# Attention scores as three fp32r products of rounded parts, from the second batch on

**Profile.** One profiled execution on the slowest core, in us unless ns is written; L12 is line 12 of the kernel. 1 busy time (PEld: TensorE's weight loads), 2 busy tenths in 40 slices (PEclk: granted clock), 3 DMA queues, 4 the chain that ended last, 5 costly groups with the idle time before them and its releaser, 6 DMA issues.

```text
span 1944.7 us, 22078 instructions
## 1 busy us (share of the span) xinstructions
PE 1804.2 (93%) x7392; PEld 1292.9 (66%) x7392; DVE 1303.1 (67%) x2643; ACT 993.0 (51%) x2030; POOL 693.8 (36%) x465
## 2 busy tenths in 40 slices
PE   8898978998989899999999999999999999999797
PEld 3343456776666776777767876677758877777576
DVE  7898867777677668778775587877865344434412
ACT  5565265666653446656643465665632354444221
POOL 4678233436463523333322223324312222222122
PEclk9998998998998999999998999999999999999899
DMA  8665553135373744233253633323333442332340
GB/s 306 258 238 205 227 189 129 66 142 188 110 297 123 267 173 152 103 146 133 101 217 141 222 109 146 130 103 146 149 154 135 168 151 87 130 130 87 130 173 22
DMA packets 37841, 305.64 MB, mean 157 GB/s; under 512 B 4560, under 2 KB 4944, under 8 KB 20064
## 3 DMA queue, kind: packets, MB, share of 16 engines
q1 hardware_dynamic: 35136, 285.31, 39.3%
q10 hardware_dynamic: 2592, 18.93, 2.6%
HBM read 229.77 MB, written 74.45 MB: 156 GB/s over the span
## 4 chain that ended last, share of the span: by engine, by line
PE 59%; DVE 15%; ACT 9%; POOL 6%; DVEq 5%; DMA 3%; issue 3%; ACTq 1%; POOLq 0%; SPq 0%
PE ps L1354 12%; PE ps L1356 12%; PE ps L1355 12%; PE ps L1399 7%; PE ps L1431 5%; POOL sh L537 3%; DVE qk L944 2%; PE ps L1335 2%; PE ps L1496 2%; PE ps L1346 2%; DMA ws<-in_wset 1%; DVE PrPT L968 1%; ACT signs L701 1%; DVE wkv L1053 1%; POOL w L547 1%
## 5 line engine op out<-in xcount | busy, mean ns | idle before, releaser
L1354 PE MATMUL ps<-xh,w 128*128 128x512 f32 x768 | 304.0, 396 | 6.5 <-ACT rc L855 2.7
L1356 PE MATMUL ps<-xh,w 128*128 128x512 f32 x768 | 299.5, 390 | 0.0
L1355 PE MATMUL ps<-xl,w 128*128 128x512 f32 x768 | 299.2, 390 | 0.0
L537 POOL TENSOR_TENSOR sh<-sh,rope 128x512 f32<-128x512 f32 x128 | 191.0, 1494 | 277.6 <-ACT sh L737 231.7
L1399 PE MATMUL ps<-qk 128*128 128x128 f32 (+3 forms) x512 | 177.9, 468 | 21.8 <-DVE qk L944 21.8
L701 ACT ACTIVATE signs<-tk,cand,sgn 128x512 bf16<-128x512 f32 x186 | 150.5, 814 | 87.6 <-DVE cand L999 73.6
L1431 PE MATMUL ps<-PrPT,Vg 128*128 128x512 f32 (+3 forms) x512 | 162.5, 462 | 29.4 <-ACT PrPT L750 26.7
L1354 PE MATMUL ps<-w,oh 128*128 128x512 f32 x448 | 185.4, 414 | 3.4 <-POOL ol L558 3.4
L553 POOL TENSOR_TENSOR ol<-of,oh 128x512 fp32r<-128x512 f32 x64 | 82.9, 1296 | 290.1 <-ACT oh L762 290.1
L746 ACT ACTIVATE PrPT<-ps,nmax 128x128 f32<-128x128 f32 (+3 forms) x256 | 132.6, 526 | 98.6 <-DVE nmax L960 97.7
L1355 PE MATMUL ps<-w,oh 128*128 128x512 f32 x448 | 179.1, 400 | 0.0
(11 more groups left out here) (188 smaller groups left out, 3663.9 us busy)
## 6 DMA issues: line engine op xcount, KB each, us to landing
w<-w_scratch SPq DMA_DIRECT2D x78, 2048.0 KB, 8.0
w_scratch<-w SPq DMA_DIRECT2D x18, 2048.0 KB, 10.3
ws<-in_wset SPq DMA_DIRECT2D x36, 512.0 KB, 5.6
kvr_scratch<-h SPq DMA_DIRECT2D x48, 256.0 KB, 4.7
w_scratch<-w ACTq DMA_DIRECT2D x6, 2048.0 KB, 7.5
wkv<-kvr_scratch SPq DMA_DIRECT2D x16, 768.0 KB, 4.4
qk<-in_wset ACTq DMA_DIRECT2D x10, 512.0 KB, 11.0
sim_scratch<-simst SPq DMA_DIRECT2D x4, 1024.0 KB, 8.8
```

The source lines that it names most:

```text
L537: tt(sh[:, a, :], sh[:, a, :], rope[:, 1, :], ALU.mult).then_inc(s_rs, 1)
L1354: mm(dst, ah, bh, start=start, stop=False, skip_group_check=True)
L1355: mm(dst, ah, bl, start=False, stop=False, skip_group_check=True)
L1356: ins = mm(dst, al, bh, start=False, stop=stop, skip_group_check=True)
```

**Old kernel.**

| | before |
|---|---|
| time, median of 3 runs (lowest to highest) | 1943.32 us (1943.07 to 1946.87) |
| the profiled execution | 1946.54 us, span 1944.7 us |
| TensorE busy, mean granted clock | 1804.2 us (93%), 0.969 |
| TensorE weight loads (overlap the products) | 1292.9 us (66%) |
| VectorE busy | 1303.1 us (67%) |
| ScalarE busy | 993.0 us (51%) |
| GpSimd busy | 693.8 us (36%) |
| share of the chain of waits that ended last: TensorE, VectorE, ScalarE, GpSimd | 59%, 15%, 9%, 6% |
| score products (L1399), busy, and idle time of TensorE before them | 177.9 us, 21.8 us, waiting for `qk` of L944 |
| weighing of the values (L1431), busy, and idle before | 162.5 us, 29.4 us, of it 26.7 waiting for L750 |
| one subtraction of 128x512 on GpSimd (L553) | 1296 ns |

**Computes.**

```python
q = (h @ wq + bq).reshape(b, s, H, HD).transpose(0, 2, 1, 3)
k = (h @ wk + bk).reshape(b, s, H, HD).transpose(0, 2, 1, 3)
v = (h @ wv + bv).reshape(b, s, H, HD).transpose(0, 2, 1, 3)
...
q = q * cos + _rotate_half(q) * sin
k = k * cos + _rotate_half(k) * sin
scores = jnp.einsum('bhqd,bhkd->bhqk', q, k) / math.sqrt(HD)
causal = jnp.tril(jnp.ones((s, s), bool))
scores = jnp.where(causal[None, None], scores, jnp.finfo(jnp.float32).min)
probs = jax.nn.softmax(scores.astype(jnp.float32), axis=-1).astype(q.dtype)
out = jnp.einsum('bhqk,bhkd->bhqd', probs, v)
```

**Patch.** From the second batch on, ScalarE casts the rotated query and key of each head to fp32r (`rotated_hi`), GpSimd subtracts the cast from the original (`rotated_lo`), and TensorE forms the scores as high x high, low x high and high x low (`split_scores`) into the same accumulators. The mask product stays. The first batch is as before. The new tile `qs` lies in the space of the weight staging tile `ws`, which the first batch alone uses.

```diff
@@ -189,6 +189,8 @@
         rinv = sb("rinv", [P, TC])
         lg = sb("lg", [P, 6, TC, E])
         r1 = sb("r1", [P, 6, TC])
+        with ExitStack() as late:
+            qs = sb("qs", [P, 2, 2, T], F32R, stack=late)
         ws = sb("ws", [P, 2, HALF])
         tk = sb("tk", [P, TC, T])
@@ -548,6 +552,11 @@
                        wh[:, slot, 2 * hf:2 * hf + 2, :].rearrange("p c n -> p (c n)"),
                        ALU.subtract).then_inc(s_split, 1)
 
+            def rotated_lo(G, hh):
+                for a in range(2):
+                    pool.wait_ge(s_qkh, 8 * (G - NG) + 2 * hh + a + 1)
+                    tt(qs[:, a, 1, :], qk[:, hh % 2, a, :], qs[:, a, 0, :], ALU.subtract).then_inc(s_qkl, 1)
+
             def head_lo(n, hh):
                 pool.wait_ge(s_Oh, n + 1)
                 tt(ol[:, hh, :], of[:, hh % 2, :], oh[:, hh, :], ALU.subtract).then_inc(s_Os, 1)
@@ -588,19 +597,27 @@
                     if b > 0 and g == 0:
                         root(("out", b - 1))
                     both_sines(0)
+                    if b > 0:
+                        rotated_lo(G, 0)
                     both_sines(1)
                     if more:
                         ev_products(4 * b + 4 + g)
                     if b == 0 and g > 0 and n0 - 1 not in AHEAD:
                         weight_lo(n0 - 1)
+                    if b > 0:
+                        rotated_lo(G, 1)
                     head_lo(4 * G, 0)
                     both_sines(2)
+                    if b > 0:
+                        rotated_lo(G, 2)
                     if more:
                         sum_products(4 * b + 4 + g)
                     if b == 0 and n0 not in AHEAD:
                         weight_lo(n0)
                     head_lo(4 * G + 1, 1)
                     both_sines(3)
+                    if b > 0:
+                        rotated_lo(G, 3)
                     if b == 0 and n0 + 1 not in AHEAD:
                         weight_lo(n0 + 1)
                     head_lo(4 * G + 2, 2)
@@ -736,6 +753,11 @@
                 if a == 0 or hh < 2:
                     ins = A(sh[64:128, a, :], ps[0:64, bank, :], ACT.Identity, bias=bias[0:64, :])
                 ins.then_inc(s_sh, 1)
+
+            def rotated_hi(G, hh, a):
+                act.wait_ge(s_rope, 8 * G + 2 * hh + a + 3)
+                act.wait_ge(s_S, 16 * G + 4 * hh)
+                nc.scalar.copy(qs[:, a, 0, :], qk[:, hh % 2, a, :]).then_inc(s_qkh, 1)
 
             def s_tile(t):
                 return [ps[:, SA, 0:P], ps[:, SA, P:3 * P], ps[:, SB, 0:3 * P], ps[:, SC, 0:4 * P]][t]
@@ -815,6 +837,9 @@
                     swapped(G, g, 0, 1)
                     if "keys" in at:
                         count(b + 1)
+                    if b > 0:
+                        rotated_hi(G, 0, 0)
+                        rotated_hi(G, 0, 1)
                     swapped(G, g, 1, 0)
                     swapped(G, g, 1, 1)
                     if "queries" in at:
@@ -826,6 +851,9 @@
                             count(b + 1)
                         if hh == 3 and "again" in at:
                             count(b + 1)
+                        if hh == 0 and b > 0:
+                            rotated_hi(G, 1, 0)
+                            rotated_hi(G, 1, 1)
                         if hh == 0:
                             for t in range(TC):
                                 act.wait_ge(s_V, 4 * G + 4 + t + 1)
@@ -840,6 +868,9 @@
                             swapped(G, g, hh + 1, 0)
                             swapped(G, g, hh + 1, 1)
                         pt_out(n)
+                        if b > 0 and 1 <= hh < 3:
+                            rotated_hi(G, hh + 1, 0)
+                            rotated_hi(G, hh + 1, 1)
                         if b == 0 and (g > 0 or hh > 0) and n0 + hh - 1 not in AHEAD:
                             weight_hi(n0 + hh - 1)
                         if f"weighed{hh}" in at:
@@ -1401,6 +1432,24 @@
                     mm(dst[:, t * P:(t + 1) * P], identr[:, :], causal[:, :], start=False, stop=True,
                        skip_group_check=True).then_inc(s_S, 1)
 
+            def split_scores(G, hh):
+                i = 8 * (G - NG) + 2 * hh
+                qh, ql, kh, kl = qs[:, 0, 0, :], qs[:, 0, 1, :], qs[:, 1, 0, :], qs[:, 1, 1, :]
+                dsts = [ps[:, SA, 0:P], ps[:, SA, P:3 * P], ps[:, SB, 0:3 * P], ps[:, SC, 0:4 * P]]
+                pe.wait_ge(s_qkh, i + 2)
+                for t, dst in enumerate(dsts):
+                    mm(dst, qh[:, t * P:(t + 1) * P], kh[:, 0:(t + 1) * P], start=t != 1, stop=False,
+                       skip_group_check=True)
+                    mm(dst[:, t * P:(t + 1) * P], identr[:, :], causal[:, :], start=False, stop=False,
+                       skip_group_check=True)
+                for a in range(2):
+                    pe.wait_ge(s_qkl, i + a + 1)
+                    for t, dst in enumerate(dsts):
+                        ins = mm(dst, (ql, qh)[a][:, t * P:(t + 1) * P], (kh, kl)[a][:, 0:(t + 1) * P], start=False,
+                                 stop=a == 1, skip_group_check=True)
+                        if a == 1:
+                            ins.then_inc(s_S, 1)
+
             def values(b, g):
                 G = b * NG + g
                 ready(b, g, 0)
@@ -1473,7 +1522,10 @@
                     project_qk(b, g, 1)
                     for hh in range(GH):
                         n = 4 * G + hh
-                        scores(n, hh)
+                        if b > 0:
+                            split_scores(G, hh)
+                        else:
+                            scores(n, hh)
                         if hh == 0:
                             values(b, g)
                         elif hh < 3:
```

More of the change, by code:

```diff
@@ L319, in decoder @@
         s_S = sem("S")
+        s_qkh = sem("qk_high")
+        s_qkl = sem("qk_low")
         s_nm = sem("nm")
```

**Predicted.** TensorE, busy for 93% of the span, was taken as the bound. Costs less savings made about 1.9 us per group, 15 us slower over eight groups; the last batch about 1 us faster: 14 us slower, 1957 us, range 1936 to 1973.

**Outcome.** Slower: a run takes 3.9% more time than it did.

The changed kernel takes 2020.15 us (median of 4 runs, 2015.89 to 2024.87), against 1943.19 us for the kernel before in the same comparison: a ratio of 1.0393, with a 95% interval from 1.0368 to 1.0417. It is 77 us slower. The forecast was 1957 us, with a range that ended at 1973.

What follows compares the result with a forecast made beforehand.

Steps and rivals of the forecast that it cites:

- the term for the subtractions: GpSimd, two subtractions per head at 1.3 us each: expected to reach TensorE in the second and third batch, without a cost in the sum.
- the casts: ScalarE, two per head at 0.62 us each: 1.15 us for head 0 and 1.24 for heads 2 and 3 per group.
- the later maxima: Head 2, second and third batch: no tile complete before the third product, so maxima and normalising come about 0.5 us later.
- the key's cast of 0.62 us: Heads 2 and 3, second and third batch: ScalarE's cast adds 0.62 us behind TensorE's existing wait for the rotated key.
- The wait of 1.29 us: Heads 2 and 3 before the change: TensorE's wait for the rotated key, taken as the base for the added cast.
- Head 0: Second and third batch: ScalarE's chain is full, so 1.24 us of casts ahead of the value copies cost 1.15 us.
- Head 1: Second and third batch: no added wait counted, only the 0.25 us saved on TensorE's scores.
- The saving on TensorE: Score products: 2.3 us per head in place of 2.55, 0.25 us saved per head, 12 us over 48 heads.
- The last batch: Less on ScalarE: heads 2 and 3 lose 0.35 us and win 0.25, heads 0 and 1 win 0.25; about 1 us faster.

**Why the prediction was wrong.**

The prediction had the direction and missed the size: 14 us slower was forecast, 77 measured.

**The main cause.** GpSimd's 96 subtractions, which make the low parts of query and key, read two tiles in SBUF, and an instruction of VectorE that also reads two there takes about 1 us longer in these traces when it begins just after one of them. The addition that finishes the rotated key takes 1.74 us in place of 0.69; a small step of the top-k search, where it met a subtraction, took 1.05 to 1.08 in place of 0.16. The subtractions also push back GpSimd's sine products, and where one of these then stood beside an instruction of the next batch's scan, that took 1.77 us in place of 0.74. TensorE waits for VectorE's results, directly and through ScalarE. With the subtractions alone, no casts, the kernel took 2006.65 us, 59.9 us above the same kernel without them (1946.75 us). With the subtractions replaced by memsets, which stand in the same places of GpSimd's order but read nothing, it took 1945.32 us. VectorE was busy for 1303.1 us before, 1362.7 with the subtractions alone and 1303.0 with the memsets, with 2,643 instructions each time. So what costs is mainly that GpSimd reads beside VectorE, and not that it is occupied. The memsets were shorter, though, 952 ns against a mean of 1367, so that a smaller part for the length alone is not excluded.

The Trainium skill, in "SBUF — State Buffer", section "Who interferes with whom", states this as a rule: an instruction of VectorE with two inputs in SBUF contends with an instruction of GpSimd that reads SBUF, and not with one that only writes it. By that rule the memsets cost VectorE's addition nothing, and the trace agrees: 0.69 us within 1.85 us of memsets. It also states that one with at most one SBUF input, outside the modes that use two ports, does not contend; the trace agrees, since VectorE's cosine product, which reads PSUM and one table, has a mean of 745 ns before and after, and none of its 128 took over 753.

**The step that failed** is the term for the subtractions. The prediction named them as added work of 1.3 us each on GpSimd and expected them to reach TensorE, but its sum has nothing for them: its costs are the casts and the later maxima. They measured 59.9 us. Behind this lies that it took VectorE's instructions as fixed, most plainly for heads 2 and 3, where it put "the key's cast of 0.62 us" behind an unchanged wait for the key. The wait of 1.29 us that it read there was that of two groups in eight, with an addition of 1.74 us in it, which already ran beside a GpSimd instruction; elsewhere the wait was 0.60 and 0.25 us and the addition usually took 0.69. After the change 22 of the 32 key additions in the second and third batch were stretched, against 8 before, and the wait is 1.94 us in 14 of 16 such heads.

The addition by itself isn't the whole of it. With the query's subtraction held back until the key's addition had ended, and no work removed, none of these 32 additions was stretched; the addition's mean over all 128 fell from 983 to 801 ns and the time by 14.5 us. The other 62 us stayed, as the subtractions then met other instructions of VectorE.

**Head 0.** Here 1.15 us was forecast, for two casts put ahead of the value copies. For the casts that was right: with the casts and no subtractions TensorE's wait for the copied probabilities rose from 0.17 to 1.28 us in most groups. In the changed kernel it was 2.60. The rest comes from VectorE, whose maxima for this head came 2 us later, through two instructions of about 1.05 us more each, the addition and one of the scan. What follows such a wait was not in the sum at all: in the group looked at, TensorE's granted clock was 0.66 and 0.50 until 3.7 us after it started again, so that the weighing took 3.64 us in place of 2.23.

**Head 1** was counted as a gain of 0.25 us. Its subtractions stood behind the products of the next batch's scan in GpSimd's order, and its scores took 3.53 us on average in place of 2.55. Moved ahead of them, they took 2.55, and the time fell by 8.9 us.

**The saving on TensorE** was mis-sized: 0.25 us a head was forecast, 0.08 measured (2.47 against 2.55 us). The high pass with the masks came out near the sum, 1.13 us, the two other passes at 0.67 each in place of about 0.6. (At the 0.24 us that it read for 512 columns, three passes over 1,280 columns make 1.80 us and not 1.75.) With the products alone the kernel was 3.6 us slower than before, where the forecast's terms for them, 12 us saved and 0.5 us a group for the later maxima, make 8 faster.

**The casts** were judged about rightly: the forecast's terms for them, 1.15 and 1.24 us in eight groups and 0.7 in the four of the last batch, make 22 us, and with the casts but no subtractions the kernel took 1963.35 us, 16.6 us above the products alone. That is close to the forecast time of 1957, which so came out nearly right for a kernel without the subtractions, in part by luck: the products cost 12 us more than their terms and the casts 5 less. The direction rests on a cost that was there, but not on the main one. The three costs, 3.6 for the products, 16.6 for the casts and 59.9 for the subtractions, add to 80.1 us, close to the 77.0 of the whole. In single places they don't add up: ahead of head 0's weighing TensorE waits 2.72 us with the subtractions alone and 2.60 with both.

**The last batch** was forecast as 1 us faster; its 16 heads took about 1 us longer and had waits of 0.20 us ahead of most scores of heads 2 and 3. There ScalarE and GpSimd have no scan and no search, and the change is nearly neutral.

What stays open: how the 59.9 us divide between the stretched instructions, the later place of GpSimd's other work, and the lower clock after the waits that they cause. VectorE's extra busy time is no measure of it by itself: with head 1's subtractions moved it was 1362.6 us, more than in the changed kernel (1344.6), and the kernel was faster.

**What to carry to other kernels.**

An instruction moved to GpSimd is not paid for by GpSimd's idle time alone: look at which VectorE instructions with two SBUF inputs run at that moment, and price them at their duration beside a GpSimd read (1.74 us for the key's addition here) and not at their median (0.69). A row whose duration is far above the median of its group, as one addition of 1.74 us in the kernel before was, is a warning to be followed up before it is used as a base. Where the work must be on GpSimd, order it so that it doesn't meet the instruction that the bottleneck waits for. Here one wait that did this gave back 14.5 us of 77, and no more, since VectorE had other instructions of that kind on the same path.

**What the runs showed of the hardware.**

- VectorE's addition of two 128x512 fp32 tiles in SBUF took 0.69 us alone or beside a GpSimd memset, and 1.74 to 1.77 us where it began just after a GpSimd subtraction of the same size. Its cosine product, with one input in PSUM, kept 745 ns.
- The delay doesn't depend on VectorE having much to do: its instruction on two elements per partition, 0.16 us before, took 1.08 us when it began 0.24 us after a GpSimd subtraction, and ended 0.02 us after it.
- GpSimd's instructions were longer beside VectorE too: a subtraction took 1.25 us at the least, and 1.97 us where it ran beside two instructions of the scan on VectorE.
- Products of narrow tiles cost more than their columns: a pass over 128, 256, 384 and 512 columns took 0.67 us as fp32r, while a product of 512 columns alone starts every 0.23 to 0.24 us, which makes 0.59 us for 1,280 columns.
- A GpSimd memset of 1,024 fp32 elements per partition took 952 ns, less than a subtraction of 512 (about 1290).
- After 2.5 us without a product TensorE's granted clock averaged 0.66 over the first 1.5 us of work and was 0.50 over the next 2.2.
